# Routing weights of a mixture layer spread by DMA row broadcasts instead of one-hot products

**Profile.** How to read it: one execution, slowest core, us unless ns; L and a number is a source line. 1 busy time by engine, 2 the same in 40 slices (tenths; PEclk the granted TensorE clock), 3 DMA queues, 4 the chain that set the end, 5 groups by cost and what they waited for, 6 DMA issues and landing times.

```text
span 1138.3 us, 15426 instructions
## 1 busy us (share of the span) xinstructions
PE 960.7 (84%) x5190; PEld 762.5 (67%) x5190; DVE 773.4 (68%) x2146; ACT 490.1 (43%) x1060; POOL 345.3 (30%) x366
## 2 busy tenths in 40 slices
PE   1538773738699999899999997979999899999995
PEld 1426532526599999676677665769999766677664
DVE  4776659576688898766376525769898866467623
ACT  2437482437445455443343225435455533423330
POOL 1526640226656665300000002156666500000000
PEclk9868885768899999899999998989999999999997
DMA  6000000000000000000000000000000000000002
GB/s 226 1 0 1 1 1 1 1 0 1 1 1 1 2 1 1 1 1 1 1 1 1 1 1 1 1 1 1 1 1 1 1 1 1 1 1 1 1 1 74
DMA packets 6336, 9.51 MB, mean 8 GB/s; under 512 B 625, under 2 KB 4721, under 8 KB 6001
## 3 DMA queue, kind: packets, MB, share of 16 engines
q1 hardware_dynamic: 6256, 8.52, 2.3%
HBM read 6.42 MB, written 2.10 MB: 7 GB/s over the span
## 4 chain that ended last, share of the span: by engine, by line
PE 72%; DVE 12%; issue 7%; ACT 6%; POOL 1%; DMA 0%; DVEq 0%; ACTq 0%
PE PS L720 21%; PE PS L813 11%; PE PS L847 10%; PE PS L777 3%; PE PS L801 3%; PE PS L615 3%; PE PS L839 2%; PE PS L802 2%; PE PS L645 2%; PE PS L702 2%; PE PS L822 1%; DVE xn L1348 1%; PE PS L566 1%; DVE acc L1591 1%; PE PS L630 1%
## 5 line engine op out<-in xcount | busy, mean ns | idle before, releaser
L1121 ACT ACTIVATE prod<-PS,gate_s 128x192 f32<-128x192 f32 x384 | 140.1, 417 | 125.2 <-PE PS L720 120.6
L1591 DVE SCALAR_TENSOR_TENSOR acc<-PS,gate_s,acc 128x192 f32<-128x192 f32 x512 | 188.1, 406 | 7.0 <-PE PS L720 5.6
L720 PE MATMUL PS<-wqkv_h,xt_h 128*128 128x384 f32 x512 | 181.4, 354 | 2.4 <-ACT prod L1121 2.3
L720 PE MATMUL PS<-wqkv_l,xt_h 128*128 128x384 f32 x512 | 173.9, 340 | 0.0
L720 PE MATMUL PS<-wqkv_h,xt_l 128*128 128x384 f32 x512 | 173.9, 340 | 0.0
L1162 ACT ACTIVATE p_t<-PS 128x512 f32<-128x512 f32 (+3 forms) x160 | 84.0, 532 | 202.6 <-PE PS L804 122.5
L1660 DVE TENSOR_TENSOR mx_s<-PS,att_t 128x512 f32<-128x512 f32 x128 | 87.3, 687 | 95.1 <-PE PS L839 81.9
L847 PEld LDWEIGHTS PS<-late,mx_s 128*128 128x128 f32 x1024 | 133.7, 193 | 26.7 <-issue 20.8
L813 PE MATMUL PS<-p_t,qkv 128*65 128x512 f32 (+3 forms) x320 | 143.5, 534 | 0.0
L847 PE MATMUL PS<-late,mx_s 128*128 128x128 f32 x1024 | 137.6, 278 | 1.2 <-DVE X L1668 1.2
L1627 DVE TENSOR_REDUCE row_max<-PS 128x1 f32<-128x512 f32 (+3 forms) x160 | 94.3, 608 | 46.8 <-PE PS L777 33.2
(11 more groups left out here) (248 smaller groups left out, 1774.8 us busy)
## 6 DMA issues: line engine op xcount, KB each, us to landing
out_dram<-X SPq DMA_DIRECT2D x1, 2048.0 KB, 8.7
raw<-wqkv_dram SPq DMA_DIRECT2D x1, 1536.0 KB, 6.9
late<-late_dram SPq DMA_DIRECT2D x1, 1024.5 KB, 8.9
raw<-split_dram SPq DMA_DIRECT2D x1, 896.0 KB, 8.8
early<-early_dram SPq DMA_DIRECT2D x1, 745.5 KB, 4.2
w_gx<-w_in_dram SPq DMA_DIRECT2D x8, 1.0 KB, 3.8
w_ga<-w_a_dram SPq DMA_DIRECT2D x8, 1.0 KB, 2.0
X<-x_dram SPq DMA_DIRECT2D x2, 0.5 KB, 9.7
```

What stands on the lines that cost most here:

```text
L720: last = nc.tensor.matmul(bank(4 + g % RING)[:, 0:2 * QKV], x_part[:, par, tok], w_part[:, cols], start=(m == 0), stop=(m == 2))
L1121: nc.scalar.activation(prod[:, t % 2, 2 * m + h, :], bank(4 + g % RING)[:, h * QKV:(h + 1) * QKV], ACT.Copy, scale=gate_s[:, par, t, e:e + ...
L1591: last = v.scalar_tensor_tensor(acc[:, q, h, :], y, weight, acc[:, q, h, :], ALU.mult, ALU.add)
```

**Starting point.**

- time, median of 3 runs: 1141.31 us (1141.04 to 1141.38)
- the profiled execution: its own time, its span: 1140.05 us, 1138.3 us
- TensorE matmuls (PE) busy: 960.7 us, 84%
- TensorE weight loads (PEld) busy: 762.5 us, 67%
- VectorE (DVE) busy: 773.4 us, 68%
- ScalarE (ACT) busy: 490.1 us, 43%
- GpSimd (POOL) busy: 345.3 us, 30%
- DMA: 9.51 MB, mean 8 GB/s
- path that ended last, by engine: PE 72%, DVE 12%, issue 7%, ACT 6%

**Reference program.**

```python
rw = _gating(hidden_states, sim_matrix, gates)          # (b, t, 16): routing weights
q = jnp.einsum('bte,bted->btd', rw, jnp.einsum('btc,ecd->bted', hidden_states, q_proj))
k = ...                                                  # the same with k_proj
v = ...                                                  # the same with v_proj
scores = jnp.einsum('bqd,bkd->bqk', q, k) * scale        # one head of 64, causal
attn = jnp.einsum('bqk,bkd->bqd', jax.nn.softmax(scores, axis=-1), v)
mixed = attn[:, :, None, :] * rw[..., None]              # (b, t, 16, 64)
return jnp.einsum('bted,edc->btc', mixed, o_proj)
```

**Patch.** The rows of routing weights are transposed unsplit (16 rows instead of 64), stored from `rw_t` to a buffer in the device's memory, and read back by two DMAs for each group, each of which reads one row 64 times into half of the partitions of a slot of `mx_s`. VectorE multiplies in place. `mx_s` has 8 slots instead of 4. The one-hot products, the table with its load and its rounding copy, and GpSimd's split of the weights go; the products no longer count in the order of events, nor in the turns of the shared banks.

```diff
-PE_COST = {... "bc": 0.23, "og": 0.87}
+PE_COST = {... "bc": 0.0, "og": 0.87}
-SHARED = [e for e in ORDER if e[0] in ("nm", "sum", "rw", "bc")]
+SHARED = [e for e in ORDER if e[0] in ("nm", "sum", "rw")]
+SLOTS = 8
+        spread = nc.dram_tensor("spread", (2, CHUNKS, E, CHUNK), F32, kind="Internal").ap()
-        pick = sb("pick", [P, E // 2, P], F32R)
-        mx_s = sb("mx_s", [P, RING, CHUNK])
-        rw_s = sb("rw_s", [P, TILES, 4 * E])
-        rw_t = sb("rw_t", [P, 2, CHUNK], F32R)
+        mx_s = sb("mx_s", [P, SLOTS, CHUNK])
+        rw_t = sb("rw_t", [E, 2, CHUNK])
 ...
 # SyncE
+            for s in (3, 5):
+                for c in range(CHUNKS):
+                    for g in range(E // 2):
+                        if g == 0:
+                            sp.wait_ge(sem("rwt_ready", s), nth(s, ("rw", c, 0)))
+                            sp.dma_start(spread[REP[s], c], rw_t[:, c % 2, :]).then_inc(sem(f"rwt_kept_{c % 2}"), 16)
+                            sp.wait_ge(sem(f"rwt_kept_{c % 2}"), 16 * ((REP[s] * CHUNKS + c) // 2 + 1))
+                        if nth(s, ("og", c, g)) > SLOTS:
+                            sp.wait_ge(sem("og_done", s), nth(s, ("og", c, g)) - SLOTS)
+                        for side in range(2):
+                            sp.dma_start(mx_s[side * HD:(side + 1) * HD, g % SLOTS, :],
+                                         spread[REP[s], c, 2 * g + side:2 * g + side + 1, :].broadcast_to([HD, CHUNK])).then_inc(sem(f"spread_in_{g % SLOTS}"), 16)
 ...
 # GpSimd
-                own.settle()
-                for tile, value in ((rw_s[:, :, :], 0.0), (rw_t[4 * E:P, :, :].bitcast(F32), 0.0), (k_one[HD:HD + CT, :].bitcast(F32), 1.0), (qkv[:, :, QKV:VONE], 1.0)):
+                pool.wait_ge(sem("xn_ready", s), after(C0 + 1))
+                for tile, value in ((k_one[HD:HD + CT, :].bitcast(F32), 1.0), (qkv[:, :, QKV:VONE], 1.0)):
 ...
-                pool.wait_ge(sem("gates_kept", s), C0 + CHUNKS)
-                high = rw_s[:, :, 0:E]
-                own.did(nc.gpsimd.tensor_copy(high.bitcast(F32R), gate[:, :, :]))
-                own.settle()
-                nc.gpsimd.tensor_tensor(rw_s[:, :, 2 * E:3 * E], gate[:, :, :], high, ALU.subtract).then_inc(sem("rw_ready", s), 1)
 ...
 # TensorE
                 def weights(c, n):
-                    pe.wait_ge(sem("rw_ready", s), REP[s] + 1)
+                    pe.wait_ge(sem("gates_kept", s), C0 + c + 1)
                     shared_left(("rw", c, n))
                     for t in range(CT):
-                        last = nc.tensor.transpose(bank(shared_bank(("rw", c, n)))[0:4 * E, t * P:(t + 1) * P], rw_s[:, CT * c + t, :], ident[:, :])
+                        last = nc.tensor.transpose(bank(shared_bank(("rw", c, n)))[0:E, t * P:(t + 1) * P], gate[:, CT * c + t, :], ident[:, :])
-                def spread(c, g):
-                    if g == 0:
-                        pe.wait_ge(sem("rwt_ready", s), nth(s, ("rw", c, 0)))
-                    shared_left(("bc", c, g))
-                    nc.tensor.matmul(bank(shared_bank(("bc", c, g))), pick[:, g, :], rw_t[:, c % 2, :], start=True, stop=True).then_inc(sem("bc_done", s), 1)
 ...
 # ScalarE
-                        act.wait_ge(sem("bc_done", s), (E // 2) * (C0 + c - 1))
-                    nc.scalar.activation(rw_t[0:4 * E, c % 2, :], bank(shared_bank(("rw", c, n)))[0:4 * E, :], ACT.Copy).then_inc(sem("rwt_ready", s), 1)
+                        act.wait_ge(sem(f"rwt_kept_{c % 2}"), 16 * ((C0 + c) // 2))
+                    nc.scalar.activation(rw_t[:, c % 2, :], bank(shared_bank(("rw", c, n)))[0:E, :], ACT.Copy).then_inc(sem("rwt_ready", s), 1)
 ...
 # VectorE
-                then(v.tensor_copy(pick[:, :, :], wt["pick"].rearrange("p (g n) -> p g n", n=P)))
 ...
                 def spread(c, g):
-                    dve.wait_ge(sem("bc_done", s), nth(s, ("bc", c, g)))
+                    slot = g % SLOTS
+                    dve.wait_ge(sem(f"spread_in_{slot}"), 2 * 16 * ((nth(s, ("bc", c, g)) - 1) // SLOTS + 1))
                     if g == 0:
                         dve.wait_ge(sem("att_ready", s), ATT * (C0 + c) + 2)
-                    if nth(s, ("bc", c, g)) > RING:
-                        dve.wait_ge(sem("og_done", s), nth(s, ("bc", c, g)) - RING)
-                    v.tensor_tensor(mx_s[:, g % RING, :], bank(shared_bank(("bc", c, g))), att_t[:, c % 2, :], ALU.mult).then_inc(sem("mx_done", s), 1)
+                    v.tensor_tensor(mx_s[:, slot, :], mx_s[:, slot, :], att_t[:, c % 2, :], ALU.mult).then_inc(sem("mx_done", s), 1)
 ...
-    "split": {"wo1": (0, P, O), "win2": (0, P, OC * R), "pick": (0, P, E // 2 * P)},
+    "split": {"wo1": (0, P, O), "win2": (0, P, OC * R)},
```

More of the change, by code:

```diff
@@ L86, in counted @@
     return REP[s] * CHUNKS, REP[s] * TILES
-PE_COST = {"prep": 0.9, "low": 0.0, "max": 0.23, "nm": 0.22, "st": 0.46, "pv": 0.86, "sum": 0.9, "rw": 0.9, "bc": 0.23, "og": 0.87}
+PE_COST = {"prep": 0.9, "low": 0.0, "max": 0.23, "nm": 0.22, "st": 0.46, "pv": 0.86, "sum": 0.9, "rw": 0.9, "bc": 0.0, "og": 0.87}
 PV_LAG = 2
@@ L753, in shared_left @@
                         pe.wait_ge(sem("rwt_ready", s), nth(s, before))
-                    if before[0] == "bc":
-                        pe.wait_ge(sem("mx_done", s), nth(s, before))
                 def prep(c, n):
@@ L846, in project_out @@
                     for t in range(CT):
-                        last = nc.tensor.matmul(bank(5)[:, t * D:(t + 1) * D], mx_s[:, g % RING, t * P:(t + 1) * P],
+                        last = nc.tensor.matmul(bank(5)[:, t * D:(t + 1) * D], mx_s[:, g % SLOTS, t * P:(t + 1) * P],
                                                 wt["wo"][:, g, :], start=(g == 0 and t == 0), stop=(g == E // 2 - 1),
@@ L865, in experts @@
                 for kind, c, n in ORDER[len(EARLY):]:
-                    if kind not in ("low", "add"):
+                    if kind not in ("low", "bc", "add"):
                         {"prep": prep, "max": maximum, "nm": negated, "st": scores, "pv": values, "sum": sums, "rw": weights,
-                         "bc": spread, "og": project_out}[kind](c, n)
+                         "og": project_out}[kind](c, n)
             def heads(s):
@@ L1299, in split_weights @@
                 own.did(v.tensor_copy(wo1_h[:, :], wt["wo1"]))
-                own.did(v.tensor_copy(win2_r[:, :, 0:R], wt["win2"]))
-                then(v.tensor_copy(pick[:, :, :], wt["pick"].rearrange("p (g n) -> p g n", n=P)))
+                then(v.tensor_copy(win2_r[:, :, 0:R], wt["win2"]))
                 own.did(v.tensor_tensor(win2_r[:, :, R:2 * R], wt["win2"], win2_r[:, :, 0:R].bitcast(F32), ALU.subtract))
@@ L1812, in laid_out @@
     seg[:, 0] = 0.0
-    pick = np.zeros((4, 2, E, E // 2, 2, HD), np.float32)
-    for e in range(E):
-        pick[:2, 0, e, e // 2, e % 2] = 1.0
     q, kk, v = (i[f"L1_ffn_{n}_proj"] for n in "qkv")
@@ L1840, in laid_out @@
         "gates": np.broadcast_to(i["L1_ffn_gates"], (P, E)),
-        "pick": pick.reshape(P, E // 2 * P),
         "wo": i["L1_ffn_o_proj"].reshape(E * HD // P, P, D).transpose(1, 0, 2).reshape(P, E * HD),
```

**Forecast.** TensorE was taken as the limit in the attention halves, busy 29.4 to 29.5 of every 30 us. 1141.3 - 28.2 (products removed) - 4 (small gains) + 4 (VectorE less covered) = 1113 us, range 1105 to 1123.

**After the run.** The kernel now needs 0.88% less time.

The changed kernel takes 1131.07 us (median of 12 runs, 1126.55 to 1137.5) beside 1141.34 us of the kernel before (12 runs, 1140.59 to 1143.09): a ratio of 0.9912, 95% interval 0.9893 to 0.993. It is 10.3 us faster; 28.3 us were forecast, and the range given ended at 1123.

What follows compares the result with a forecast made beforehand.

Steps and rivals of the forecast that it cites:

- The sum of the removal: Attention halves of both mixture stages: 64 one-hot products fewer on TensorE in each, 2 x 14.1 = 28.2 us off the path.
- The step that failed: Where VectorE is already busy 22.63 of 30 us: thinner TensorE work covers reductions and multiplies less, 4 us taken back.
- The small gains at the start and of the bank and split waits: No TensorE waits for the shared bank or GpSimd's split; no table copy, half a megabyte less load at start: 4 us.
- The loads: Per chunk, sixteen 128 KB loads issued a chunk ahead, with 25 us or so to land: no wait on them expected.
- The multiply: VectorE's multiply by the routing weights stays near 687 ns with its operand in SBUF instead of PSUM.

**Why the prediction was right on the removal and wrong on the time.**

**The main cause.** Taking the one-hot products off TensorE was worth about what was forecast, and the change gave about half of it back where the output groups of one chunk end and those of the next begin (seven such boundaries in each attention half). It set the cost of a spread, the event that brings a group's routing weights over the partitions, from 0.23 to 0.0 in the table that orders the events, and that put the first output group of a chunk close behind the update of x for the chunk before. At 12 of the 14 boundaries TensorE then waits 1.0 to 1.4 us for VectorE's update of x, its statistics and its first multiply: 13.8 us of matmul idle time in front of the output products that the kernel before didn't have. With the old cost of 0.23 put back in the changed kernel, and nothing else, it took 1117.95 us in place of 1131.07, 13.1 us less. With the changed order kept and only the statistics (0.87 us) moved behind the first three multiplies, it took 1119.37 us, 11.7 us less; so the chain through VectorE is what TensorE waited for.

**The sum of the removal: right, a little high.** The prediction took 0.22 us for each of 128 products from the path that ended last, not the 531 ns of their row, and so 28.2 us. From the last projection to the last output group, each attention half is timed by these rows of the trace (line, times, duration in ns, first and last start in us; L720 and L729 are the projections of the mixture, L847 the output products). The kernel before:

```profile
L720 PE MATMUL PS<-wqkv_h,xt_h x256: 332/337/668, 314.0 to 467.1; 128*128 128x384 f32 x128
...
L847 PE MATMUL PS<-late,mx_s x512: 270/275/377, 487.3 to 690.1; 128*128 128x128 f32 x171
...
L720 PE MATMUL PS<-wqkv_h,xt_h x256: 335/337/668, 751.6 to 904.7; 128*128 128x384 f32 x128
...
L847 PE MATMUL PS<-late,mx_s x512: 270/275/422, 922.8 to 1126.7; 128*128 128x128 f32 x171
```

The changed kernel:

```profile
L729 PE MATMUL PS<-wqkv_h,xt_h x256: 336/337/668, 315.9 to 469.0; 128*128 128x384 f32 x128
...
L847 PE MATMUL PS<-late,mx_s x512: 270/275/560, 485.9 to 684.4; 128*128 128x128 f32 x171
...
L729 PE MATMUL PS<-wqkv_h,xt_h x256: 336/337/668, 746.3 to 899.4; 128*128 128x384 f32 x128
...
L847 PE MATMUL PS<-late,mx_s x512: 270/275/422, 917.6 to 1116.2; 128*128 128x128 f32 x171
```

The changed kernel with the old order:

```profile
L729 PE MATMUL PS<-wqkv_h,xt_h x256: 336/337/668, 315.9 to 468.9; 128*128 128x384 f32 x128
...
L847 PE MATMUL PS<-late,mx_s x512: 271/275/551, 486.8 to 679.2; 128*128 128x128 f32 x171
...
L729 PE MATMUL PS<-wqkv_h,xt_h x256: 336/337/668, 742.0 to 895.1; 128*128 128x384 f32 x128
...
L847 PE MATMUL PS<-late,mx_s x512: 270/275/550, 913.2 to 1104.1; 128*128 128x128 f32 x171
```

The halves go from 223.0 and 222.0 us to 215.4 and 216.8, 12.8 us less in all; with the old order to 210.3 and 209.0, 25.7 us less. That is what the loads in place of products are worth where the order doesn't spoil it, with the waits that left together with the products. (The whole profiled execution with the old order was 22.5 us shorter; the rest was lost ahead of the halves and between them.)

The Trainium skill's page "Perfetto Trace Analysis", section "Identifying the Most-Contended Engine", says that the busy share of matmuls is not a good measure of how near TensorE is to its limit, because pipelined instructions look smaller in the trace. Here the busy time of one group misleads the other way: the products' row had 67.0 us, with overlap, and the two halves got 25.7 us shorter without them.

**The step that failed.** The prediction let VectorE give back 4 us because "the thinner TensorE work leaves reductions and multiplies less covered". The place was half seen and the size was not: 13.1 us. It took two windows of 30 us for every one (in others inside the halves of the kernel before TensorE was busy 27.5 to 29.7 us), and in a busy share over 30 us a stall of 1 us at a boundary doesn't show. The prediction had no term for the order of events, and it passed over the one line of the diff that says where the first output group goes. Followed through the order, that line puts a chain of 1.12 us of update, 0.87 us of statistics and 0.68 us of multiply between two output groups with too little of TensorE's other work between them, and it is paid for at 12 of the 14 boundaries. Put together, the two halves gained 25.7 us in place of 28.2, 12.9 us of it went to the order in place of the 4 us given back, and of the 4 us of small gains nothing was seen.

**The small gains at the start and of the bank and split waits: not seen.** The prediction put 4 us on these. The largest, 3.5 us of waiting for the multiply to free the shared bank, stood at the ends of the two halves, where TensorE has little else left to do. There the wait only changed its name: TensorE's wait for the update of x grew from 1.2 to 6.4 us, with the new order and with the old. From the end of the last value product to the first output group of the last chunk it took 3.2 us before and after. The wait for GpSimd's split was 1.0 us and is gone. At the start, the last projection of the first mixture starts at 469.0 us in the changed kernel and at 467.1 us in the kernel before; with the loads of all later chunks cut to one row each at 468.0 us, and in the kernel before with the new order, which keeps the table and its load, at 469.5 us. So nothing was gained ahead of the mixture, and what moves there by 1 to 2 us doesn't follow the table. The shorter load of the split weights (384 KB) landed in 7.5 to 8.6 us in the four kernels that have it, that of 896 KB in 8.8 and 9.5 us. Why these starts differ was not tried.

**The loads: right.** No multiply waited noticeably for one. They landed in 2.9 us, a chunk ahead of their use. With the broadcast traffic cut from 33.5 to 4.7 MB the kernel took 1129.75 us, 1.3 us under the changed kernel, whose runs spread over 11 us.

**The multiply: right.** It was expected to stay near 687 ns and took 684 ns from SBUF. The Trainium skill's page "VectorE: DVE Perf Modes", section "The perf-mode tier table (the rule you actually need)", gives a float32 operation on two tensors the plain rate whether its operands lie in SBUF or PSUM; the two rows agree.

**What stays open.** The changed kernel's runs spread over 11 us (1126.55 to 1137.5), those of the kernel before over 2.5 us. The old order in the changed kernel spread over 4.2 us in 4 runs. Nothing here shows what spreads them. One thing that differs between like places is TensorE's granted clock. In the profiled execution of the changed kernel it was 0.50 of full speed, the lower level of 1.2 GHz, from 572 to 575 us, behind a wait of 1.40 us at a boundary, and an output group took 2.06 us there in place of 1.16; in the other half the group behind a wait of 1.41 us ran at full clock. Over whole runs the mean granted clock was 0.914 to 0.928 in the changed kernel and 0.929 to 0.932 in the kernel before. With the old order put back it was 0.918 to 0.924, so it doesn't account for the 13.1 us; what it takes from the gain of the removal was not separated.

**What to carry to other kernels.**

Where a table of costs lays out the order of engines that run in order, an operation that moves off an engine should not simply be set to zero there without a look at what it kept apart: here its cost was also the distance between a consumer and the chain that feeds it. Before such a change, walk through the new order at each phase boundary and price the chain that the first consumer then waits for (here update, statistics, multiply: 2.7 us, behind a product of 0.68 us that VectorE still has to finish) against the work left in between. What isn't needed by that consumer, like the statistics here, goes behind it.

**What the runs showed of the hardware.**

A DMA that reads one row of 2 KB 64 times into 64 partitions (128 KB) landed in 2.9 us at the median (2.6 to 4.4), and 256 of them moved 33.5 MB beside a TensorE that was 90 to 92% busy (199.16 of 220 us, 196.67 of 213 us) without a measurable cost (1131.07 us, and 1129.75 with 4.7 MB). On SyncE's queue such an issue took 596 ns at the median; where seven in eight of them brought one row only, the median was 253 ns, and the kernel was no faster.

```profile
L395 SPq DMA_DIRECT2D mx_s<-spread x256: 444/596/1763, 477.9 to 1102.4; - x128
```

That row is from the changed kernel, the instructions of the tile `mx_s` (duration in ns: lowest, median, highest). Putting a float32 operand of VectorE's multiply into SBUF instead of PSUM saved 3 ns of 687.
